# Adding each gather to its ring slot inside the transfer, and a new order of the first loads, in a two-layer graph network on one core

## Chip, cores and metric

The kernel runs on one core of one Trainium2 chip. The metric is the time of one execution on the device in microseconds. Three runs of the kernel before gave 1845.7, 1829.43 and 1834.47 us; the median is 1834.47 us. The profile is of one further execution.

## What is computed

The reference passes 1250 nodes of 512 features through two graph layers over the same 40,000 edges, sorted by destination. All of it is fp32. Cut to what matters:

```python
# layer 0: attention over edges, then a feed-forward net
h  = layer_norm(x, ln1_g, ln1_b)
xl, xr = h @ Wl, h @ Wr
e  = einsum(leaky_relu(xl[src] + xr[dst], 0.2), att)      # 8 heads
alpha = segment_softmax(e, dst)
x1 = x + segment_sum(alpha * xl[src], dst) + gat_bias
u  = x1 + gelu(layer_norm(x1, ln2_g, ln2_b) @ W1 + b1) @ W2 + b2
x2 = layernorm(x + u)
# layer 1: edge messages, then two matrix products with batch norm
msg  = relu(x2[src] + edge_attr @ W_e + b_e)              # edge_attr: 40000 x 64
aggr = segment_sum(msg, dst)
h    = silu(bn(((1 + eps) * x2 + aggr) @ V1 + c1))
out  = layernorm(x2 + silu(bn(h @ V2 + c2)))
```

The change touches `msg`, the edge messages of layer 1, and the loads and the first LayerNorm at the start of layer 0.

## The kernel before, in words

Nodes lie in 10 tiles of 128 rows (`NT = 10`) and 20 windows of 64 destination rows (`NW = 20`). Edges are cut into 176 groups of 256 (`NG = 176`), each group belonging to one window, and each group into two tiles of 128 edges: 352 tiles (`T = 352`). The five instruction streams are written out by hand and meet only at semaphores, so the order within each engine is the order of its Python loop. There is no scheduler.

**Start.** SyncE (SP) loads `x` in parts (`x_tiles`), with the two weight matrices `Wlr` between the first part and the others. VectorE (DVE) takes the statistics of the first three node tiles (`x_stats(0, 3)`), adds eps to the variance (L988), ScalarE (ACT) takes the square root (`root`, L598), DVE the reciprocal (L991). Then DVE prepares the parameters (`constants`), among them the row `att_bc`, which ACT's queue loads by a broadcast to 128 partitions (L579), and normalizes the first rows into `zt` (L1006). TensorE (PE) transposes them (L1414), ACT scales them into `hT` (L604), and PE multiplies with both weight matrices (L1437), 16 recorded matmuls for each node tile. The ten tiles follow one another in this way. Results go to `xl_sb`, which SP stores to the table `xl_tab` in HBM (`store_left`, L329), and to `xr_hi`/`xr_lo`, which SP moves into `xr_tab` (`move_right`, L336). Each has two buffers. GpSimd (POOL) clears buffers with memsets (L472 to L475), the largest being `acc` with 5980 elements on each partition (L475). After the loads of `x` SP also issues one copy of all 40,000 edge rows, 10 MB, from the input into the padded table `ea_pad` (L323); it stands ahead of every `store_left` and `move_right` on SP's queue.

**Attention** follows, with a gather of `xl_tab` rows for each edge tile (L512), then the feed-forward net with 1250 x 2048 x 512 products twice.

**Edge messages.** For group G and its tiles t = 2G and 2G + 1 of 128 edges:

- SP loads the group's edge features, 256 rows of 64, into `ea_g` (`edge_features`, L403), four groups ahead.
- ACT takes their high part (`edge_hi`, L738), DVE their low part (`edge_rest`, L1211). PE transposes both (`edge_T`, L1621), ACT copies the result out (`edge_T` of ACT, L743). PE multiplies it with the two parts of the edge weights (`edge_project`, L1631) into one of four PSUM banks (`pr_bank`). It waits for `t_ready` of tile t - 4, which frees the bank.
- POOL gathers 128 rows of 512 floats of `x2_tab` by `src_idx` into slot t % 24 of the ring `rows2` (L557). It waits for `ag2_done` of tile t - 24 (the slot is free) and for `t_ready` of tile t - 6 (`LEAD = 6`).
- DVE waits for the gather and for the projection and adds the PSUM bank to the slot (`project_rows`, L1244); this sets `t_ready`.
- ACT waits for `t_ready` and applies Relu in place (`rectify_rows`, L754); this sets `m2_ready`.
- PE waits for `m2_ready` and multiplies the slot with a one-hot matrix of the destinations (`sum_messages`, L1641), which DVE has built (`window_onehot`, L1216). DVE adds the sum of a group to its window in `acc2` (`add_window`, L1227).

In iteration G of its loop PE does `edge_T(G + 2)`, `edge_project` of tiles 2G + 2 and 2G + 3, and `sum_messages` of tiles 2G and 2G + 1. The names in the profile leave the digits out: `rows` is also `rows2`, `acc` also `acc2`, `x_tab` is `x2_tab`.

## Time and profile before

| | us |
|---|---|
| median of three runs (1829.43 to 1845.7) | 1834.47 |
| the profiled execution | 1845.09 |
| its span, first to last instruction | 1843.1 |
| of it the start, 0 to 113 | 113 |
| attention, 113 to 770 | 657 |
| normalization and feed-forward net, 770 to 1079 | 309 |
| edge messages, 1079 to 1683 | 604 |
| last two products and output, 1683 to 1843 | 160 |

The profiled execution took 2 us more than its span. In the rows below an engine's busy time is the time in which it worked on recorded instructions; "idle before" is the gap ahead of an instruction, with what ended it. "Issue" means that the engine waited for nothing that the profile shows, and "remote" that the releaser is not seen. PE's records are marked where they are issued, and their ends are modelled. PEclk is the granted TensorE clock as a share of full speed.

### The profile page before, as it was taken

How to read it: one execution, taken by the hardware profiler on the slowest of the kernel's cores; microseconds unless marked ns; L12 is line 12 of the kernel's file. 1: busy time of each engine (PE TensorE's matmuls, PEld its weight loads, DVE VectorE, ACT ScalarE, POOL GpSimd, SP SyncE). 2: the span in 40 equal slices, each digit the busy share in tenths (PEclk: the TensorE clock that was granted, in tenths of full speed). 3: DMA queues.
4: the chain of work that ended last, by engine and by line, in shares of the span. 5: the costliest groups of instructions: out<-in, count | busy, mean ns of one | idle time of the engine just before them, and what ended most of it. 6: DMA issues, size and time to landing. Idle time of an engine off the chain costs nothing.

```text
span 1843.1 us, 31436 instructions
## 1 busy us (share of the span) xinstructions
PE 1575.2 (85%) x9848; PEld 940.9 (51%) x9848; DVE 1032.4 (56%) x2046; ACT 812.4 (44%) x1804; POOL 799.2 (43%) x777
## 2 busy tenths in 40 slices
PE   6867999999899999799999977877777777778996
PEld 3335667667667667444444733434334344444554
DVE  6425788777787777840000446656566565664314
ACT  2215666666566666332020124544455454454322
POOL 4043666666676676400000035555555555552000
PEclk9978999998899999899999989899899998989998
DMA  9665676676677666410000356666666666662001
GB/s 312 174 185 142 190 205 194 201 208 189 183 205 201 197 195 184 182 57 1 0 0 0 86 153 202 184 183 186 184 185 181 173 176 170 171 176 70 0 0 56
DMA packets 153075, 273.86 MB, mean 149 GB/s; under 512 B 66106, under 2 KB 93138, under 8 KB 152208
## 3 DMA queue, kind: packets, MB, share of 16 engines
q0 software_dynamic: 56784, 188.63, 35.5%
q1 hardware_dynamic: 95632, 82.49, 15.7%
q8 instruction: 81, 1.33, 0.3%
q14 instruction: 82, 0.67, 0.1%
q10 hardware_dynamic: 496, 0.74, 0.1%
HBM read 255.55 MB, written 18.92 MB: 149 GB/s over the span
## 4 chain that ended last, share of the span: by engine, by line
PE 69%; another core or an unknown queue 10%; DVE 5%; issue 5%; DMA 4%; ACT 4%; POOL 1%; DVEq 1%; ACTq 0%; SPq 0%; POOLq 0%
PE ps L1631 8%; PE ps L1596 7%; PE ps L1641 7%; PE ps L1612 7%; PE ps L1503 7%; PE ps L1458 6%; PE ps L1450 6%; PE ps L1469 5%; PE ps L1699 4%; PE ps L1679 4%; PE ps L1621 2%; PE ps L1437 2%; ACT rows L754 2%; DMA gat<-xl_tab,src_idx 2%
## 5 line engine op out<-in xcount | busy, mean ns | idle before, releaser
L512 POOL DMA_INDIRECT gat<-xl_tab,src_idx x352 | 405.2, 1151 | 281.3 <-issue 81.6
L557 POOL DMA_INDIRECT rows<-x_tab,src_idx x352 | 338.6, 962 | 261.3 <-DVE rows L1244 123.1
L1244 DVE TENSOR_TENSOR rows<-rows,ps 128x512 f32<-128x512 f32 x352 | 240.6, 684 | 219.2 <-remote 105.2
L1641 PE MATMUL ps<-rows,onehot 128*64 128x256 f32 x1408 | 228.2, 432 | 128.3 <-ACT rows L754 102.2
L640 ACT ACTIVATE zr<-ps 128x512 f32<-128x512 f32 x352 | 196.9, 600 | 185.9 <-PE ps L1458 139.3
L754 ACT ACTIVATE rows<-rows 128x512 f32<-128x512 f32 x352 | 222.5, 632 | 63.3 <-DVE rows L1244 50.2
L1089 DVE TENSOR_TENSOR gat<-gat 128x1024 f32<-128x1024 f32 x176 | 203.8, 1219 | 57.3 <-ACT gat L650 46.3
L1450 PE MATMUL ps<-ident_r,gat_r 128*128 128x128 f32 x1408 | 181.0, 252 | 57.5 <-ACT zr L640 30.4
L1641 PEld LDWEIGHTS ps<-rows,onehot 128*64 128x64 f32 x1408 | 85.3, 146 | 250.6 <-ACT rows L754 123.7
L1450 PEld LDWEIGHTS ps<-ident_r,gat_r 128*128 128x128 f32 x1408 | 154.7, 147 | 86.5 <-issue 42.6
L743 ACT CAST eaT<-ps 128x256 fp32r<-128x256 f32 x176 | 65.5, 372 | 268.9 <-remote 130.8
L1458 PE MATMUL ps<-ot,xr_now 128*128 128x256 f32 x704 | 175.8, 333 | 1.4 <-issue 1.4
L1503 PE MATMUL ps<-gat,onehot 128*64 128x260 f32 x1408 | 166.3, 388 | 1.0 <-DVE gat L1089 0.7
L1631 PE MATMUL ps<-We_hi,eaT 128*128 128x512 f32 x352 | 162.0, 460 | 0.0
L1631 PE MATMUL ps<-We_lo,eaT 128*128 128x512 f32 x352 | 148.0, 420 | 0.0
L1596 PE MATMUL ps<-hT,W_sb 128*128 128x512 f32 (+1 forms) x384 | 138.7, 519 | 1.7 <-DVE hT L1178 1.7
L1612 PE MATMUL ps<-W_sb,hid 128*128 128x512 f32 (+1 forms) x320 | 137.8, 592 | 0.0
L542 POOL TENSOR_TENSOR rstd<-rstd,exponent 128x1 f32<-128x1 f32 (+4 forms) x7 | 6.8, 976 | 293.3 <-DVE rstd L988 287.0
L1503 PEld LDWEIGHTS ps<-gat,onehot 128*64 128x64 f32 x1408 | 99.4, 138 | 57.4 <-issue 11.5
L1469 PE MATMUL ps<-zr,att_pad 128*32 128x256 f32 x1408 | 122.6, 406 | 6.6 <-issue 3.2
L634 ACT CAST xr_now<-xr_tab 128x512 fp32r x176 | 109.1, 621 | 34.7 <-issue 31.7
L727 ACT ACTIVATE hid<-ps,par 128x512 f32<-128x512 f32 (+1 forms) x48 | 29.2, 608 | 208.3 <-PE ps L1596 208.2
(282 smaller groups left out, 2062.6 us busy)
## 6 DMA issues: line engine op xcount, KB each, us to landing
rel_all<-rel_tab SPq DMA_DIRECT2D x176, 128.0 KB
ea_g<-ea_pad SPq DMA_DIRECT2D x176, 64.0 KB
ea_pad<-in_edge_attr_dram SPq DMA_DIRECT2D x1, 10000.0 KB, 34.3
gat<-xl_tab,src_idx POOLq DMA_INDIRECT x352
rows<-x_tab,src_idx POOLq DMA_INDIRECT x352
W_sb<-in_L_gnn_W_dram SPq DMA_DIRECT2D x4, 1024.0 KB, 13.8
W_sb<-in_L_gnn_W_dram SPq DMA_DIRECT2D x16, 256.0 KB, 5.1
pen<-pen_tab SPq DMA_DIRECT2D x176, 8.0 KB
```

The source lines that it names most:

```text
L512: g.indirect_dma_start(out=gat[:, ring_of(i, u), :], out_offset=None, in_=xl_tab[:, :], in_offset=bass.IndirectOffsetOnAxis(ap=src_idx[:, ...
L557: g.indirect_dma_start(out=rows2[:, t % RING, :], out_offset=None, in_=x2_tab[:, :], in_offset=bass.IndirectOffsetOnAxis(ap=src_idx[:, t:t ...
L754: a.activation(rows2[:, t % RING, :], rows2[:, t % RING, :], ACT.Relu).then_inc(S["m2_ready"], 1)
L1244: v.tensor_tensor(rows2[:, t % RING, :], rows2[:, t % RING, :], ps[:, pr_bank[t % 4], :], ALU.add).then_inc(S["t_ready"], 1)
L1450: tm.matmul(ps[:, at % Z_BANKS, c2 * CE + k * P:c2 * CE + (k + 1) * P].bitcast(FR), gat_r[:, ring_of(i, 2 * j + k), cp * HW + c2 * P:cp * ...
L1458: m = tm.matmul(ps[:, at % Z_BANKS, c2 * CE:(c2 + 1) * CE], xr_now[:, j, c * P:(c + 1) * P], ot[:, i % 2, j * CE:(j + 1) * CE], start=Fals ...
L1469: m = tm.matmul(ps[32 * j:32 * (j + 1), MISC, 0:CE], att_pad[:, c, :], zr[:, j, c, :], start=(c == 0), stop=False)
L1503: m = tm.matmul(ps[b * WD:(b + 1) * WD, 4 + j, 0:SW], onehot[:, i % 4, u, :], gat[:, ring_of(i, u), b * HW:b * HW + SW], start=(u % 2 == 0 ...
L1596: m = tm.matmul(ps[:, f1_bank[n % 4], 0:w], W1_sb[:, c, f * P:(f + 1) * P], hT[:, c, ch * D:ch * D + w], start=(c == 0), stop=(c == FC - 1))
L1612: m = tm.matmul(ps[0:r, 4 + t % 2, :], hid[:, f, (t - 4 * ch) * P:(t - 4 * ch) * P + r], W2_sb[:, f, :], start=(f == 0), stop=(f == F1 // ...
L1631: m = tm.matmul(ps[:, pr_bank[t % 4], :], eaT[:, G % 2, k * P:(k + 1) * P], tab[:], start=(part == 0), stop=(part == 1))
L1641: m = tm.matmul(ps[b * WD:(b + 1) * WD, SUM_BANK[G % 3], 0:SB], onehot2[:, G % 4, k, :], rows2[:, t % RING, b * SB:(b + 1) * SB], start=(k ...
```

## The change

It has two parts.

**Edge messages.** DVE no longer adds. It waits for the projection and for the slot (`ag2_done` of tile t - 24) and copies the PSUM bank into the ring slot. The gather then runs with `compute_op=ALU.add`: the transfer adds the gathered rows to what lies in the slot. POOL therefore waits for the copy (`t_ready` of the same tile) and, for the distance of six, for the Relu (`m2_ready` of tile t - 6) in place of the add. ACT waits for the gather. So that copies run ahead, Relu, sums and window adds lag by `FRONT = 5` groups, which is ten tiles, behind projections and copies in the loops of PE, ACT and DVE.

**Start.** The first square root is done by POOL as a power of -0.5, which gives the inverse root at once, as all later ones but two already are. Two of POOL's memsets stay ahead of the list gathers (`xl_sb`), and the three large ones and four small loads come behind them. DVE normalizes the first two tiles before `constants`, and the scaling of `att_bc` becomes a step of its own at t = 1. The copy of the edge rows is cut into ten pieces of 1 MB: nine follow one `move_right` each, the tenth stands behind the last load of the attention stage. The first two loads of `rel_all` are issued ahead of the last `store_left`.

```diff
+FRONT = 5
@@ SyncE
-            sp.wait_ge(S["w_in1"], 32)
-            for part in x_part:
-                sp.wait_ge(part, 16)
-            k = 320
-            sp.dma_start(ea_pad[0:E, :].rearrange("(a b) c -> a (b c)", a=k),
-                         ea.rearrange("(a b) c -> a (b c)", a=k)).then_inc(S["ea_pad_in"], 16)
+            def copy_edges(t):
+                part = slice(t * E // NT, (t + 1) * E // NT)
+                sp.dma_start(ea_pad[part, :].rearrange("(a b) c -> a (b c)", a=32),
+                             ea[part, :].rearrange("(a b) c -> a (b c)", a=32)).then_inc(S["ea_pad_in"], 16)
...
                 store_left(t)
                 move_right(t)
+                copy_edges(t)
...
+            destinations(0)
+            destinations(1)
             store_left(NT - 1)
-            destinations(0)
             move_right(NT - 1)
-            destinations(1)
...
+            copy_edges(NT - 1)
             sp.wait_ge(S["sc_done"], 2 * NB)
@@ GpSimd, start
+            inverse_root(rstd[:, 0:3])
             for s in range(2):
                 g.memset(xl_sb[:, s, :], 0.0).then_inc(S["cur_zero"], 1)
-            g.memset(pen[:], 0.0).then_inc(S["cur_zero"], 1)
-            g.memset(cur[:], 0.0).then_inc(S["cur_zero"], 1)
-            g.memset(acc[:], 0.0).then_inc(S["cur_zero"], 1)
...
+            g.memset(pen[:], 0.0).then_inc(S["cur_zero"], 1)
+            g.memset(cur[:], 0.0).then_inc(S["cur_zero"], 1)
+            g.memset(acc[:], 0.0).then_inc(S["cur_zero"], 1)
@@ GpSimd, edge messages
             for t in range(T):
-                if t >= RING:
-                    pool.wait_ge(S["ag2_done"], t - RING + 1)
+                pool.wait_ge(S["t_ready"], t + 1)
                 if t >= LEAD:
-                    pool.wait_ge(S["t_ready"], t - LEAD + 1)
-                    pool.sem_inc(S["gate"], 1)
+                    pool.wait_ge(S["m2_ready"], t - LEAD + 1)
+                pool.sem_inc(S["gate"], 1)
                 g.indirect_dma_start(
                     out=rows2[:, t % RING, :], out_offset=None, in_=x2_tab[:, :],
-                    in_offset=bass.IndirectOffsetOnAxis(ap=src_idx[:, t:t + 1], axis=0),
+                    in_offset=bass.IndirectOffsetOnAxis(ap=src_idx[:, t:t + 1], axis=0), compute_op=ALU.add,
                 ).then_inc(gath[t % RING], 16)
@@ ScalarE
             def rectify_rows(t):
-                act.wait_ge(S["t_ready"], t + 1)
+                act.wait_ge(gath[t % RING], gath_base[t % RING] + 16 * (t // RING) + 16)
...
-            for G in range(NG):
-                rectify_rows(2 * G)
+            for G in range(NG + FRONT):
+                if G >= FRONT:
+                    rectify_rows(2 * (G - FRONT))
                 if G + 2 < NG:
                     edge_T(G + 2)
-                rectify_rows(2 * G + 1)
+                if G >= FRONT:
+                    rectify_rows(2 * (G - FRONT) + 1)
@@ VectorE
-            x_stats(0, 3)
-            constants()
+            x_stats(0, 3, False)
...
             z_rows(0)
             z_rows(1)
+            constants()
...
             def project_rows(t):
-                dve.wait_ge(gath[t % RING], gath_base[t % RING] + 16 * (t // RING) + 16)
+                need(dve, S["ag2_done"], t - RING + 1)
                 dve.wait_ge(S["tw_done"], t + 1)
-                v.tensor_tensor(rows2[:, t % RING, :], rows2[:, t % RING, :], ps[:, pr_bank[t % 4], :], ALU.add).then_inc(S["t_ready"], 1)
+                v.tensor_copy(rows2[:, t % RING, :], ps[:, pr_bank[t % 4], :]).then_inc(S["t_ready"], 1)
@@ TensorE
-            for G in range(NG):
+            for G in range(NG + FRONT):
                 if G + 2 < NG:
                     edge_T(G + 2)
-                for t in range(2 * G + 2, min(2 * G + 4, T)):
+                for t in range(min(2 * G + 2, T), min(2 * G + 4, T)):
                     edge_project(t)
-                for t in range(2 * G, 2 * G + 2):
-                    sum_messages(t)
+                if G >= FRONT:
+                    for t in range(2 * (G - FRONT), 2 * (G - FRONT) + 2):
+                        sum_messages(t)
```

The order of instructions shows what moves. First PE at the head of the edge messages; L1621 is `edge_T`, L1631 `edge_project`, L1641 `sum_messages`. In the kernel before:

```order
996 L1621 MATMUL ps<-ident_r,ea_hl 128x128 x4
997 L1631 MATMUL ps<-We_hi,eaT 128x512
998 L1631 MATMUL ps<-We_lo,eaT 128x512
999 L1631 MATMUL ps<-We_hi,eaT 128x512
1000 L1631 MATMUL ps<-We_lo,eaT 128x512
1001 L1621 MATMUL ps<-ident_r,ea_hl 128x128 x2
1002 L1631 MATMUL ps<-We_hi,eaT 128x512
1003 L1631 MATMUL ps<-We_lo,eaT 128x512
1004 L1631 MATMUL ps<-We_hi,eaT 128x512
1005 L1631 MATMUL ps<-We_lo,eaT 128x512
1006 L1641 MATMUL ps<-rows_168,onehot_167 64x256 x4
```

In the kernel after the same lines are L1627, L1637 and L1647, and the first sum stands behind the projections of fourteen tiles (of four before):

```order
1026 L1627 MATMUL ps<-ident_r,ea_hl 128x128 x2
1027 L1637 MATMUL ps<-We_hi,eaT 128x512
1028 L1637 MATMUL ps<-We_lo,eaT 128x512
1029 L1637 MATMUL ps<-We_hi,eaT 128x512
1030 L1637 MATMUL ps<-We_lo,eaT 128x512
1031 L1647 MATMUL ps<-rows_168,onehot_167 64x256 x4
1032 L1627 MATMUL ps<-ident_r,ea_hl 128x128 x2
```

From there on the order within one group is as before: transposes, projections, sums. Only the sums belong to a group five earlier.

Second, ACT in the same place. Before, a Relu (L754) stands on either side of the copy of the transposed features (L743):

```order
1755 L743 CAST eaT<-ps 128x256
1756 L754 ACTIVATE rows_168<-rows_168 128x512
1757 L743 CAST eaT<-ps 128x256
1758 L754 ACTIVATE rows_168<-rows_168 128x512
1759 L738 CAST ea_hl<-ea_g 128x2x64
```

After, five groups of L742 (`eaT`) and L737 (`ea_hl`) come first, and then the same pattern with a Relu (L753) of ten tiles earlier:

```order
1763 L742 CAST eaT<-ps 128x256
1764 L737 CAST ea_hl<-ea_g 128x2x64
1765 L753 ACTIVATE rows_168<-rows_168 128x512
1766 L742 CAST eaT<-ps 128x256
1767 L753 ACTIVATE rows_168<-rows_168 128x512
1768 L737 CAST ea_hl<-ea_g 128x2x64
```

So a copy of `eaT` that waits for PE still holds up the Relu behind it.

Third, SP at the end of the start; L329 stores `xl`, L336 moves `xr`, L341 loads `rel_all`. Before:

```order
39 L329 DMA xl_tab<-xl_sb 128x528
40 L341 DMA rel_all<-rel_tab 128x256 x4
41 L336 DMA xr_tab<-xr_hi 64x512 x2
42 L336 DMA xr_tab<-xr_lo 64x512 x2
43 L341 DMA rel_all<-rel_tab 128x256 x4
44 L368 DMA pen<-pen_tab 8x256 x8
```

After, with a piece of the edge copy (L322) ahead:

```order
46 L322 DMA ea_pad<-in_edge_attr_dram 16x16000
47 L340 DMA rel_all<-rel_tab 128x256 x8
48 L328 DMA xl_tab<-xl_sb 128x528
49 L335 DMA xr_tab<-xr_hi 64x512 x2
50 L335 DMA xr_tab<-xr_lo 64x512 x2
51 L368 DMA pen<-pen_tab 8x256 x8
```

The loads of `rel_all` wait for nothing that the last tile produces, so they are issued while PE still works on it.

## Rows read from the trace of the kernel before

**Rows 1.** The page, sections 1 and 2: busy time, then 40 equal slices.

```profile
PE 1575.2 (85%) x9848; PEld 940.9 (51%) x9848; DVE 1032.4 (56%) x2046; ACT 812.4 (44%) x1804; POOL 799.2 (43%) x777
PE   6867999999899999799999977877777777778996
DMA  9665676676677666410000356666666666662001
GB/s 312 174 185 142 190 205 194 201 208 189 183 205 201 197 195 184 182 57 1 0 0 0 86 153 202 184 183 186 184 185 181 173 176 170 171 176 70 0 0 56
```

**Rows 2.** Windows by stage: us, then busy time (count) of each engine, clock, DMA.

```profile
core 0: us, PE busy (x) PEld busy (x) DVE busy (x) ACT busy (x) POOL busy (x), PEclk, DMA share, GB/s
1079.00:1683.00 604.00, 465.66 (x2466) 245.90 (x2467) 365.01 (x878) 296.32 (x700) 338.60 (x352) 0.91 0.64 180
...
1317.00:1358.00 41.00, 30.52 (x176) 15.91 (x174) 25.50 (x61) 20.50 (x50) 23.45 (x25) 1.00 0.68 195
```

**Rows 3.** Waits, 1079 to 1683 us: us in total, times, longest us.

```profile
ACT eaT L743 <- remote: 130.8, 39, 5.8
...
POOL rows L557 <- DVE rows L1244: 123.1, 74, 3.1
...
DVE rows L1244 <- remote: 105.2, 37, 5.3
...
POOL rows L557 <- PE ps L1641: 49.6, 45, 3.1
```

**Rows 4.** Timeline of a smooth group, 1302.4 to 1304.6 us: start, us, instruction.

```profile
1302.29 0.36 PE L1621 MATMUL ps<-ident_r,ea_hl 128*128 128x128 f32 x2
...
1303.30 0.69 DVE L1244 TENSOR_TENSOR rows<-rows,ps 128x512 f32<-128x512 f32 x1 [0.28 <-PE ps L1631]
...
1303.81 0.95 POOL L557 DMA_INDIRECT rows<-x_tab,src_idx  x1 [0.30 <-issue]
...
1304.59 0.28 PE L1621 MATMUL ps<-ident_r,ea_hl 128*128 128x128 f32 x1
```

**Rows 5.** DMA queues, 1079 to 1683 us: packets, MB, share of 16 engines' time.

```profile
q0 software_dynamic: 28160, 92.30, 53.1%
q1 hardware_dynamic: 49051, 15.92, 10.6%
```

**Rows 6.** DMA in 40 slices of 112 to 152 us.

```profile
DMA  7179999899999998777867778687787678400002
GB/s 278 58 255 273 180 237 185 224 303 324 353 382 348 309 389 279 220 190 220 232 224 199 211 199 245 215 237 169 211 245 237 199 207 211 169 0 0 0 0 77
```

**Rows 7.** Line L1259, a DVE copy out of PSUM: min/median/max ns.

```profile
L1259 DVE COPY hT<-ps x5: 690/691/692, 1683.1 to 1686.9; 128x512 f32<-128x512 f32 x5
```

**Rows 8.** Timeline of the start, 0 to 62 us: start, us, instruction.

```profile
7.61 5.07 POOL L475 MEMSET acc<- 128x5980 f32 x1
...
7.88 4.94 DVE L988 TENSOR_SCALAR rstd<-mv 128x3 f32<-128x3 f32 x1
...
14.82 1.46 DVE L1006 TENSOR_SCALAR zt<-x_t,mv,rstd 128x512 f32<-128x512 f32 x3
...
16.66 2.90 ACT L604 ACTIVATE hT<-ps,par 128x128 f32<-128x128 f32 x8 [3.61 <-PE ps L1414]
18.22 9.50 PE L1437 MATMUL ps<-Wlr,hT 128*128 128x512 f32 x16 [0.83 <-ACT hT L604]
18.94 2.71 DVE L998 BATCH_NORM_STATS2 stats<-x_t 128x6 f32<-128x512 f32 x4 [0.88 <-DMA x_t<-in_x_dram]
```

**Rows 9.** Timeline, 62 to 152 us: PE's matmul behind its long idle time.

```profile
61.14 8.52 PE L1437 MATMUL ps<-Wlr,hT 128*128 128x512 f32 x16 [8.73 <-ACT hT L604]
```

**Rows 10.** DMA issues by line, 20 to 60 us: KB each, median us to landing.

```profile
ea_pad<-in_edge_attr_dram SPq DMA_DIRECT2D x1, 10000.0 KB, 34.3
...
xr_tab<-xr_lo SPq DMA_DIRECT2D x4, 128.0 KB, 27.0
```

**Rows 11.** Line L542, POOL's power for an inverse root, 1055 to 1085 us.

```profile
L542 POOL TENSOR_TENSOR rstd<-rstd,exponent x2: 548/550/553, 1061.1 to 1074.8; 128x1 f32<-128x1 f32 x2
```

More of the change, by code:

```diff
@@ L452, in _ @@
             g.memset(half_of[:], 1.0).then_inc(S["gcol_in"], 1)
-            pool.wait_ge(S["cst"], 6)
+            g.memset(exponent[:], -0.5).then_inc(S["cst"], 1)
+            pool.wait_ge(S["cst"], 7)
             g.affine_select(out=ident[:], in_=ident[:], compare_op=ALU.is_equal, fill=0.0, base=0,
@@ L469, in _, with inverse_root @@
                             pattern=[[HB, 2], [32, LANES]], channel_multiplier=-1).then_inc(S["gcol_in"], 1)
+            roots = [0]
+            def inverse_root(o):
+                roots[0] += 1
+                pool.wait_ge(S["var_ready"], roots[0])
+                g.tensor_tensor(o, o, exponent[:, 0:o.shape[1]], ALU.pow).then_inc(S["root_ready"], 1)
+            inverse_root(rstd[:, 0:3])
             for s in range(2):
                 g.memset(xl_sb[:, s, :], 0.0).then_inc(S["cur_zero"], 1)
[L473 to L477 removed]
             pool.wait_ge(S["cols_ready"], 1)
@@ L487, in _ @@
                     ).then_inc(S["lists_in"], 16)
+            for t_, a in ((gb_bc, gat_bias), (b2_bc, b2), (be_bc, b_e), (epsc, eps)):
+                g.dma_start(t_[:], a.partition_broadcast(P)).then_inc(S["bc_in"], 16)
+            g.memset(pen[:], 0.0).then_inc(S["cur_zero"], 1)
+            g.memset(cur[:], 0.0).then_inc(S["cur_zero"], 1)
+            g.memset(acc[:], 0.0).then_inc(S["cur_zero"], 1)
             pool.wait_ge(S["bc_in"], 4 * 16)
@@ L577, in _ @@
                     act.dma_start(par_row[r0:r1, :], v.rearrange("(c p) -> c p", p=P)).then_inc(S["par_in"], 16)
-                    if j == 2:
-                        act.dma_start(att_bc[:], v.partition_broadcast(P)).then_inc(S["par_in"], 16)
                 else:
@@ L582, in _ @@
                                   v.rearrange("(c p) -> c p", p=P)).then_inc(S["par2_in"], 16)
+            act.dma_start(att_bc[:], PAR[2][1].partition_broadcast(P)).then_inc(S["par2_in"], 16)
             act.dma_start(src_pad[0:E].rearrange("(p f) -> p f", p=16),
@@ L606, in affine_T @@
                 i.then_inc(ready, 1)
-            root(rstd[:, 0:3])
             act.wait_ge(S["par_ready"], 1)
@@ L1041, in _ @@
                                     ALU.subtract).then_inc(S["xr_dve"], 1)
-                for at_, step in ((1, window_rows), (2, lane_masks), (3, more_parameters), (3, window_columns), (5, window_tables),
+                for at_, step in ((1, scale_att), (1, window_rows), (2, lane_masks), (3, more_parameters), (3, window_columns), (5, window_tables),
                                   (6, window_spread), (6, lists_in), (6, penalties), (7, lists_by_tile), (8, lane_rows),
@@ L1241, in project_rows @@
             def project_rows(t):
-                dve.wait_ge(gath[t % RING], gath_base[t % RING] + 16 * (t // RING) + 16)
+                need(dve, S["ag2_done"], t - RING + 1)
                 dve.wait_ge(S["tw_done"], t + 1)
-                v.tensor_tensor(rows2[:, t % RING, :], rows2[:, t % RING, :], ps[:, pr_bank[t % 4], :], ALU.add).then_inc(S["t_ready"], 1)
-            for G in range(NG):
-                project_rows(2 * G)
+                v.tensor_copy(rows2[:, t % RING, :], ps[:, pr_bank[t % 4], :]).then_inc(S["t_ready"], 1)
+            for G in range(NG + FRONT):
+                if G < NG:
+                    project_rows(2 * G)
                 if G and G + 2 < NG:
                     edge_rest(G + 2)
-                project_rows(2 * G + 1)
-                if G + 2 < NG:
-                    window_onehot(G + 2)
-                if G >= 2:
-                    add_window(G - 2)
+                if G < NG:
+                    project_rows(2 * G + 1)
+                if G >= FRONT and G - FRONT + 2 < NG:
+                    window_onehot(G - FRONT + 2)
+                if G - FRONT >= 2:
+                    add_window(G - FRONT - 2)
             add_window(NG - 2)
@@ L1650, in _ @@
                 edge_project(t)
-            for G in range(NG):
+            for G in range(NG + FRONT):
                 if G + 2 < NG:
                     edge_T(G + 2)
-                for t in range(2 * G + 2, min(2 * G + 4, T)):
+                for t in range(min(2 * G + 2, T), min(2 * G + 4, T)):
                     edge_project(t)
-                for t in range(2 * G, 2 * G + 2):
-                    sum_messages(t)
+                if G >= FRONT:
+                    for t in range(2 * (G - FRONT), 2 * (G - FRONT) + 2):
+                        sum_messages(t)
             pe.wait_ge(S["acc2_done"], NG)
```

30 lines of the change are left out of this document (12 added, 18 removed).

## Prediction

> **What bounds the kernel now.** I read the page first. PE is busy for 85% of the span, and its row of slices reads 9 almost throughout attention and the net (slices 5 to 23), 6 to 8 in the start (slices 1 to 4) and 7 or 8 in the edge messages, where DMA is busy again at 0.6 [rows 1]. So the two places that the change touches are those in which PE waits. The windows by stage give the edge messages 604 us for 352 tiles, 1.72 us each. PE is busy for 466 us of them, DVE for 365, POOL for 339, and the DMA engines for 0.64 of the time: nobody is full [rows 2]. The same pace holds where the granted clock is 1.0 (2.4 GHz) throughout: PE has 176 records in 41 us, at 14 a group (2466 over 176) that is 3.3 us a group [rows 2]. So the clock is not what costs most.
>
> The timeline of a smooth group shows what the loop can do. From one transpose to the next it takes 1304.59 - 1302.29 = 2.30 us, and POOL needs 0.95 + 0.30 us a gather, 2.5 us a group [rows 4]. The actual mean is 3.43. The waits say where the rest goes. ACT waits 39 times, 131 us, ahead of the copy of transposed features with no releaser in view, DVE 37 times, 105 us, ahead of the add. I read these as one event: PE reports its work late, for 3 to 5 us, and both stand still. POOL then waits 74 times, 123 us, for the add that frees its distance of six, and 45 times, 50 us, for a slot [rows 3]. The ring's wait chain passes the stall on to all engines, and POOL, which at 2.5 us a group is slower than the smooth loop, can't catch up.
>
> **Start: removed.** The timeline shows a DVE instruction on 3 numbers a partition that takes 4.94 us, from 7.88, beside POOL's memset of `acc` from 7.61 to 12.68 [rows 8]. The two end within 0.2 us of one another, and I read this as the memset holding DVE up. ACT's root, the reciprocal and `constants` follow before the first `zt` at 14.82, and PE's first product starts at 18.22 [rows 8]. After, this memset comes much later. I count anew: variance ready at 7.9 + 0.2; POOL's power 0.55 [rows 11], 8.7; two `zt` at 0.49 each, 9.7; PE's transposes beside `constants`, 1.1 us, 10.8; ACT's scaling of one tile, half of 2.90, 12.3. The first product starts at 12.3 in place of 18.2: -5.9 us. The bounds are 0, if the weights land late (they are queued ahead of the part of `x` that lands at 18.94 [rows 8]), and -6.
>
> **Start: the edge copy.** The one copy of 10 MB takes 34.3 us to land, and stores issued behind it take 27.0 us [rows 10], since it lies ahead of them. PE starves only at the end: it is idle for 8.73 us before 61.14 [rows 9], because two buffers for `xl` and `xr` cover the rest. Cut in ten, a piece takes 3.4 us of the 8.5 us of a node tile's product [rows 9], and is gone before the next store. That is -8.7 us, not -27. What is late next is PE itself, 16 records a tile without a gap. The tenth piece lands beside the end of attention: 0 to +3.4 us, I take +1. The earlier `rel_all` loads I cost at nothing: SP issues them under PE's last tile, and the gathers wait for the store of `xl_tab` behind them. `att_bc` is needed one step later and hides under PE's first products. The memsets moved behind the list gathers may now hold up a DVE operation by 5 us once; the `zt` rows are made two tiles ahead of PE, which covers it. Start together: -14.6 + 1 = -13.6 us.
>
> **Edge messages: DVE.** 352 adds at 0.69 us [rows 4] become 352 copies out of PSUM, which the nearest row gives 0.69 us [rows 7]. Nothing is saved in busy time. What changes is what the copy waits for: no longer a gather, so PE's banks are free at once, and copies run up to 14 tiles ahead. POOL gets a new wait for the copy, which ten tiles of lead cover; only the first gather pays it, +0.7 us. Behind POOL's waits stand all later gathers. In place of the add, POOL's distance of six now waits for the Relu. ACT has the copy of `eaT` ahead of each second Relu as before, so a late report of PE still stops ACT, but POOL has six gathers in flight by then and loses less than the 123 us of [rows 3].
>
> **Edge messages: the transfer.** This price decides. No row shows an accumulating transfer. A plain gather takes 53.1% of 16 engines for 604 us over 352, 0.91 us, and the other queue, 10.6%, adds 0.18 a tile [rows 5]. The lower end is 0.91: the slot is read while the row comes from HBM. The upper end is twice that, 1.82: two reads one after the other with every gap of today doubled. Between them, a gather moves 92.30 MB / 352 = 0.26 MB [rows 5], and engines that have a full queue reach 389 GB/s [rows 6], which is 0.67 us; twice is 1.35. A queue that bounds is full, so this row is the nearest, and I take 1.35. With 0.18 that is 1.53 us a tile, 539 us for the stage, still under 604.
>
> What the trace shows are copying gathers alone, at 0.91 us of all engines [rows 5]. The Trainium skill, in Collectives: The Full Stack, section "The bandwidth ceiling: the fold count and why AG ≠ RS ≠ AR", says that an add in the transfer needs two source reads on the same ring and was measured at a ratio of 1.93. By it the gather costs 0.91 x 1.93 = 1.76 us, the stage 352 x 1.94 = 682 us (an estimate by that page) and the kernel about 1900. It is one form of the first rival below; no row here shows such a transfer.
>
> POOL's instruction takes 0.95 us and its period is 1.25 [rows 4]; with two addresses to write for three it could take up to 1.9. I take it as unchanged, and it starts to bound from 1.3 us on.
>
> **The sum.** The stage can't be faster than DMA's 539, and is 604 if late reports of PE rule it alone. I take the middle, 570: -34 us. Together -34 + 0.7 - 13.6 = -46.9 us. The profiled execution took 1845.1 us, 10.6 above the median of 1834.5; so 1798 for such an execution and 1788 for the median.
>
> **Rivals.** First, DMA becomes the bound and the kernel slower. The place is the gather, the price 2 x 0.91 + 0.18 = 2.00 us a tile, 704 us, +100 in place of -34: 1834.5 + 100 + 0.7 - 13.6 = 1922. It makes the kernel slower from a gather of 1.58 us on ((604 + 12.9) / 352 - 0.18). For it speaks that today's 0.91 already holds gaps which latency makes and a second read would make again; against it the 389 GB/s of [rows 6]. 30%, and 2% for more than twice.
>
> Second, the edge stage stays at 604. PE's reports come late whatever DVE does; ACT's and PE's orders within a group are unchanged; or POOL's instruction grows to 1.4 us, which gives the same 1.7 us a tile. Then only the start is won: 1834.5 - 12.9 = 1822. For it speaks that the two waits without a releaser [rows 3] are not of the ring's making; against it the 173 us that POOL waits beside them. 16%.
>
> Third, the lead absorbs the late reports, the slot's read costs nothing, and PE's 466 busy us with some waits set the stage, about 500: 1718. Against it, PE would have to be busy for 93% of the time. 6%.
>
> My forecast, 1788, has 46%, with 1765 to 1815 as its own range. A measurement of this kernel tells about 1% from no change. Faster by more is the forecast and the third rival, 52%; the same is the second, 16%; slower the first, 32%. Over all cases the range is 1745 to 1925, which leaves out the third rival and the far tail of the first.
>
> **What would show it.** In the profile after: the first L1437 at about 12.3 us, no idle time of 9 us before another, and attention beginning near 99 us in place of 113. In the edge stage: a stage of 570 us, DMA at 0.85 to 0.95, the software queue at about 80% of the time, POOL's instruction near 0.95 us, POOL waiting for the Relu, and ACT's waits without a releaser still there. It is wrong in its main step if the queue's share over 352 tiles gives more than 1.58 us a gather, if DMA is at 1.0 with ACT waiting for gathers, or if the stage keeps 604 us with POOL idle for PE's sake.

## The result and the profile after

The change made the kernel slower: 1893.9 us against 1842.2 us, medians of ten runs each on one chip, a ratio of 1.028 (95% interval 1.026 to 1.031). The forecast was a gain of 46.9 us, and the loss is 51.7 us. The profiled execution took 1901.9 us, its span is 1899.8 us: 56.7 us more than the span before.

The windows of the kernel after, by stage (us, then busy time and count of each engine, granted clock, DMA share, GB/s):

```profile
0.00:105.00 105.00, 85.15 (x254) 40.97 (x254) 60.89 (x167) 29.15 (x63) 20.90 (x38) 0.99 0.77 240
105.00:762.00 657.00, 583.34 (x5830) 427.46 (x5830) 483.69 (x731) 388.97 (x881) 414.38 (x358) 0.92 0.69 197
762.00:1073.00 311.00, 300.19 (x844) 146.85 (x844) 66.47 (x119) 51.18 (x99) 19.82 (x16) 0.98 0.09 26
1074.00:1734.00 660.00, 475.95 (x2450) 236.73 (x2449) 370.74 (x873) 302.13 (x699) 544.68 (x352) 0.93 1.01 165
```

To compare the edge stage over many kernels I measure it from the start of the first edge gather to the start of the last Relu: 1079.5 to 1679.8 us before, 600.3 us. The same two lines after are:

```profile
L558 POOL DMA_INDIRECT rows<-x_tab,src_idx x352: 1532/1541/1667, 1074.6 to 1727.3; - x176
L753 ACT ACTIVATE rows<-rows x352: 624/630/636, 1086.8 to 1733.6; 128x512 f32<-128x512 f32 x176
```

That is 659.0 us. The account of the 56.7 us: the first edge gather comes 4.9 us earlier, the edge stage is 58.7 us longer, and what follows the last Relu takes 166.2 us in place of 163.3 (+2.9).

The durations in POOL's line (shortest, median, longest) are the ones to see. Its instruction takes 1541 ns, the shortest 1532, where the gather before took 0.95 [rows 4]. With the same gap of 0.30 us between two of them POOL issues one in 1.85 us, and 352 times that is 651 of the 659 us. The waits of the kernel after, 1080 to 1740 us (us in total, times, longest):

```profile
ACT rows L753 <- DMA rows<-x_tab,src_idx: 328.5, 325, 3.7
...
POOL rows L558 <- issue: 78.6, 258, 0.3
...
POOL rows L558 <- DVE rows L1248: 24.6, 73, 2.6
...
POOL rows L558 <- ACT rows L753: 5.7, 18, 0.5
```

ACT waits for nearly every gather. POOL waits for almost nobody: "issue" here is the 0.30 us gap, and its 91 waits for DVE and ACT, 30 us in all, are for the most part the same gap under another name. Of the two waits without a releaser that stood at 131 and 105 us before [rows 3] nothing is left in this view. But the DMA share is 1.01, and the queues of 1074 to 1734 us (packets, MB, share of 16 engines' time) show the second suspect:

```profile
q0 software_dynamic: 50688, 92.30, 89.6%
q1 hardware_dynamic: 48888, 15.78, 11.0%
```

An adding gather takes 0.896 x 660 / 352 = 1.68 us of all 16 engines, against 0.91 before; it is 144 packets in place of 80, with the same bytes [rows 5]. With 0.2 us for the other queue that is 1.89 us a tile. So the profile alone doesn't say whether POOL or the engines set the pace. Experiment e3 does.

The start, in the chain that ended last (start us, us, what):

```profile
8.40 0.89 POOL rstd L478
...
9.31 1.22 DVE zt L1010
...
10.58 1.13 PE ps L1420 x4
...
11.80 1.28 ACT L604
...
13.09 1.51 ACT hT L604 x4
...
14.65 10.18 PE ps L1443 x16
```

The memset no longer holds DVE up, the first product comes at 14.65 us instead of 18.22 [rows 8]. The last two steps of ACT have the same line: the 1.28 us of L604 are the load of ScalarE's function table, which the square root used to bring in earlier. Later in the start:

```profile
88.93 5.08 DMA rel_tab<-rel
94.02 0.35 SPq L340
...
97.44 0.43 SPq L340
...
97.97 6.82 DMA xl_tab<-xl_sb
...
105.68 1.24 POOL gat L522
```

The last product ends at 97.6 us, 15.0 us earlier than before (112.6). But SP issues the eight loads into `rel_all` first (L340), and the last store of `xl_tab`, for which the first attention gather waits, takes 6.82 us to land behind them. The first attention gather starts at 105.7 us; before it was 114.3.

### The profile page after: what moved, and what is told of

The parts are those of the page before. It is cut to its first block, busy times and chain, and to the rows that moved or that the text cites. A ratio compares the mean times of both kernels' runs of the same rounds, so it can differ in the third digit from the quotient of the medians.

```text
span 1899.8 us, 31423 instructions
## 1 busy us (share of the span) xinstructions
PE 1593.6 (84%) x9848; PEld 937.8 (49%) x9848; DVE 1035.5 (55%) x2045; ACT 819.3 (43%) x1804; POOL 1009.0 (53%) x778
## 4 chain that ended last, share of the span: by engine, by line
PE 52%; DMA 32%; issue 4%; ACT 4%; DVE 3%; POOL 2%; another core or an unknown queue 2%; SPq 1%; ACTq 0%; DVEq 0%; POOLq 0%
DMA rows<-x_tab,src_idx 29%; PE ps L1602 7%; PE ps L1509 7%; PE ps L1618 7%; PE ps L1464 6%; PE ps L1456 6%; PE ps L1475 4%; PE ps L1706 4%; PE ps L1686 4%; PE ps L1443 3%; DMA gat<-xl_tab,src_idx 2%; ACT zr L639 1%; ACT rows L753 1%; PE ps L1479 1%
## 5 line engine op out<-in xcount | busy, mean ns | idle before, releaser
L558 POOL DMA_INDIRECT rows<-x_tab,src_idx x352 | 544.7, 1547 | 115.1 <-issue 78.9
L1647 PE MATMUL ps<-rows,onehot 128*64 128x256 f32 x1408 | 239.3, 427 | 181.2 <-ACT rows L753 177.0
L753 ACT ACTIVATE rows<-rows 128x512 f32<-128x512 f32 x352 | 221.9, 631 | 329.7 <-DMA rows<-x_tab,src_idx 328.5
L1248 DVE COPY rows<-ps 128x512 f32<-128x512 f32 x352 | 240.9, 685 | 28.2 <-PE ps L1637 26.5
L1647 PEld LDWEIGHTS ps<-rows,onehot 128*64 128x64 f32 x1408 | 79.2, 143 | 329.4 <-ACT rows L753 217.6
L1215 DVE TENSOR_TENSOR ea_hl<-ea_g,ea_hl 128x128 fp32r<-128x128 f32 x176 | 51.3, 291 | 215.0 <-ACT ea_hl L737 211.8
L478 POOL TENSOR_TENSOR rstd<-rstd,exponent 128x1 f32<-128x1 f32 (+5 forms) x8 | 7.7, 964 | 296.7 <-DVE rstd L992 290.1
L1637 PE MATMUL ps<-We_hi,eaT 128*128 128x512 f32 x352 | 161.4, 458 | 0.0
L1637 PE MATMUL ps<-We_lo,eaT 128*128 128x512 f32 x352 | 147.8, 420 | 0.0
L1509 PEld LDWEIGHTS ps<-gat,onehot 128*64 128x64 f32 x1408 | 98.9, 138 | 58.4 <-issue 12.9
```

What stands on the lines that cost most here:

```text
L558: g.indirect_dma_start(out=rows2[:, t % RING, :], out_offset=None, in_=x2_tab[:, :], in_offset=bass.IndirectOffsetOnAxis(ap=src_idx[:, t:t ...
L753: a.activation(rows2[:, t % RING, :], rows2[:, t % RING, :], ACT.Relu).then_inc(S["m2_ready"], 1)
L1248: v.tensor_copy(rows2[:, t % RING, :], ps[:, pr_bank[t % 4], :]).then_inc(S["t_ready"], 1)
L1509: m = tm.matmul(ps[b * WD:(b + 1) * WD, 4 + j, 0:SW], onehot[:, i % 4, u, :], gat[:, ring_of(i, u), b * HW:b * HW + SW], start=(u % 2 == 0 ...
L1637: m = tm.matmul(ps[:, pr_bank[t % 4], :], eaT[:, G % 2, k * P:(k + 1) * P], tab[:], start=(part == 0), stop=(part == 1))
L1647: m = tm.matmul(ps[b * WD:(b + 1) * WD, SUM_BANK[G % 3], 0:SB], onehot2[:, G % 4, k, :], rows2[:, t % RING, b * SB:(b + 1) * SB], start=(k ...
```

## Experiments

One table for all. The ratio is against runs of the kernel before on the same chip, with its 95% interval. The next columns come from one profiled execution: start of the first attention gather, the edge stage as defined above, and the granted clock from the execution's row of cores. A ratio rests on 4 to 12 runs of the changed kernel. The chips differ (the kernel before has medians of 1842 to 1861 us on them), so an expectation in microseconds is to be read by its ratio.

| kernel | ratio | first attention gather | edge stage | clock |
|---|---|---|---|---|
| before | 1 | 114.3 | 600.3 | 0.935 |
| after | 1.028 (1.026 to 1.031) | 105.7 | 659.0 | 0.937 |
| e1 start alone | 0.996 (0.993 to 0.998) | 105.7 | 605.6 | 0.936 |
| e2 after, plain gather | 0.998 (0.995 to 1.000) | 105.5 | 603.0 | 0.933 |
| e3 after, half the columns | 1.025 (1.022 to 1.027) | 103.7 | 658.7 | 0.948 |
| e4 after, tiny memset | 1.026 (1.024 to 1.029) | 105.4 | 664.7 | 0.948 |
| e5 e1, store first | 0.992 (0.989 to 0.995) | 100.4 | 607.8 | 0.937 |
| e6 e1, table early | 0.993 (0.990 to 0.995) | 102.6 | 606.5 | 0.937 |
| e7 e2, lead of 10 | 0.993 (0.990 to 0.996) | 103.5 | 596.4 | 0.936 |
| e8 e2, half the columns | 0.992 (0.989 to 0.995) | 104.0 | 599.8 | 0.934 |
| e9 e5 and e6 | 0.993 (0.990 to 0.996) | 98.9 | 605.1 | 0.937 |
| e10 every other gather adds | 0.972 (0.969 to 0.975) | 104.6 | 562.3 | 0.954 |
| e11 e1, one edge copy | 1.000 (0.998 to 1.003) | 118.0 | 604.6 | 0.932 |
| e12 e9, lead of 10 | 0.992 (0.990 to 0.994) | 99.1 | 616.6 | 0.933 |
| e13 e9, memset of 256 | 0.973 (0.970 to 0.977) | 99.0 | 577.3 | 0.941 |
| e14 e9, memset of 384 | 0.966 (0.963 to 0.969) | 99.3 | 556.6 | 0.956 |
| e15 e9, memset of 512 | 0.984 (0.980 to 0.988) | 98.0 | 591.0 | 0.961 |
| e16 e2, memset of 384 | 0.971 (0.967 to 0.975) | 105.9 | 560.8 | 0.959 |
| e17 before, memset of 384 | 0.977 (0.975 to 0.980) | 117.7 | 559.7 | 0.955 |

Six of them leave out a part of the result and stand only for their time: the gathers without addition of e2, e7, e8, e10 and e16 overwrite the projection (in e10 for every other tile), and e3 and e8 fetch half of the columns. The first attention gather scatters: the nine kernels with the start of the kernel after, unrepaired and with the cut copy, have it between 103.5 and 105.9 us.

**e1, the start alone.** The start of the kernel after, with the edge stage of the kernel before (its `project_rows`, `rectify_rows`, gather loop and PE loop).

> The changed kernel with the edge stage of the kernel before (plain gather, VectorE adds, Relu and sums in the same group's turn); so only the edits of the start are left. The profile of the changed kernel has its last store of layer-2 rows 6.3 us earlier than before, so theory 'start worth 6 us, edge stage costs 60 and its drain 3': 1842.2 - 6 = 1836 us (1832 to 1840), ratio 0.997. Rival 'the start's edits gain nothing that lasts': 1842, ratio 1.000. Rival 'the whole 15 us of the earlier first product come through': 1827.

Measured 0.996: the start's edits gain 0.4%, some 8 us. The whole 15 us would be 0.992, which the interval just excludes.

**e2, a plain gather in the changed loop.**

```diff
-  ...IndirectOffsetOnAxis(ap=src_idx[:, t:t + 1], axis=0), compute_op=ALU.add,
+  ...IndirectOffsetOnAxis(ap=src_idx[:, t:t + 1], axis=0),
```

> The changed kernel with the addition taken out of the gather alone: copies ahead, lag of five groups and all waits stay, the gather overwrites the copied projection (which is thus left out of the result). Theory 'the adding gather is the cost' (by POOL's instruction of 1.54 us or by the transfer's 1.68 us of the 16 engines): instruction back at 0.95 us, POOL's period 1.25 us, stage from 663 us to 440-560, kernel 1680 to 1790 us. Rival 'the loop's new order is the cost' (copies, lag, waits): stage stays near 663, kernel 1890.

The first theory was half right. The adding gather is the whole loss (0.998 against 1.028), but the stage came back only to 603.0 us, not to 440 to 560. So the changed loop, with copies ten tiles ahead and five groups of lag, has nothing to give once the gather is plain again. It still has the waits without a releaser in view, which I read as products that PE reports late (the waits of e2, 1080 to 1680 us):

```profile
POOL rows L558 <- ACT rows L753: 179.2, 119, 3.6
ACT eaT L742 <- remote: 146.4, 45, 4.8
...
DVE rows L1248 <- remote: 97.7, 34, 4.1
```

**e3, half the columns.** POOL or the transfer?

```diff
-  out=rows2[:, t % RING, :], out_offset=None, in_=x2_tab[:, :],
+  out=rows2[:, t % RING, 0:D // 2], out_offset=None, in_=x2_tab.rearrange("n (h d) -> (n h) d", h=2),
```

The index stays as it was, so these are 128 rows of 256 out of a table with twice as many rows, and not the wanted halves.

> The changed kernel, its adding gather fetching and adding 256 columns of each of the 128 rows instead of 512 (the other half of the sum is left out): same count of rows, half the bytes. Theory P 'POOL's instruction paces': it stays at 1.54 us and the period at 1.85, stage 650-663 us, kernel 1880 to 1894, with the DMA share falling from 1.0 to 0.6-0.8. Theory D 'the 16 engines' transfer time paces': transfer 1.68 -> about 0.85-1.1 us, stage 450-560 us, kernel 1680 to 1790.

The source line of the gather and the window of the stage in e3:

```profile
L558 POOL DMA_INDIRECT rows<-x_tab,src_idx x352: 1531/1540/1666, 1073.0 to 1727.3; - x176
```

```profile
1073.00:1732.00 659.00, 469.32 (x2449) 230.97 (x2447) 369.14 (x872) 299.95 (x697) 547.89 (x352) 0.95 0.61 95
```

Theory P holds: the engines went from 1.01 to 0.61, POOL's instruction stayed at 1540 ns and the stage at 658.7 us. POOL's instruction is enough by itself to give the stage its length. Nor is it transfers in flight, or their packets (144 for a gather in both kernels), that stretch it, for the first adding gather of the kernel after, with no other edge gather ahead of it, is as long already (timeline of the kernel after):

```profile
1074.62 1.66 POOL L558 DMA_INDIRECT rows<-x_tab,src_idx  x1 [5.55 <-DVE rows L1248]
```

Whether the full transfer, at 1.89 us a tile, would be enough too if POOL were faster, no run here shows.

**e4, more work for POOL.**

```diff
+                need(pool, S["tiny_done"], t)
+                g.memset(exponent[:, 7:8], -0.5).then_inc(S["tiny_done"], 1)
                 pool.sem_inc(S["gate"], 1)
```

> The changed kernel with one tiny POOL memset (128x1) ahead of each gather. Theory P 'POOL's instruction paces': every gather comes later by the memset and its gap, guessed 0.1 to 0.25 us, times 352: +35 to +90 us over the changed kernel, 1930 to 1985. Theory D 'the transfer paces': POOL has the slack only if it was waiting for the queue: +0 to +10 us, 1894 to 1904.

The stage grew by 5.7 us: not the 35 or more of theory P, and within the 0 to 10 of theory D, which e3 refutes. So it was P's guess that a memset adds its whole time that was wrong. The source line of the memset and the timeline of POOL show why (e4, the latter 1400 to 1406 us):

```profile
L558 POOL MEMSET exponent<- x352: 98/697/722, 1072.6 to 1730.8; 128x1 f32 x176
```

```profile
1400.18 1.55 POOL L560 DMA_INDIRECT rows<-x_tab,src_idx  x1 [0.19 <-POOL exponent L558]
1401.14 0.70 POOL L558 MEMSET exponent<- 128x1 f32 x1
1402.03 1.55 POOL L560 DMA_INDIRECT rows<-x_tab,src_idx  x1 [0.19 <-POOL exponent L558]
```

The memset's record of 0.70 us begins 0.96 us into the gather, beside it, and ends 0.11 us after it. The shortest of these memsets takes 98 ns, so I read its work as lying in the gap of 0.30 us between two gathers. The period stays at 1.85. What fills the last 0.6 us of an adding gather's record, POOL's own work or a wait inside the instruction, no view shows. A gap in front of an instruction isn't always free to be added to.

**e5 and e6, two repairs of the start**, each on e1: the last store ahead of the loads into `rel_all`, and a square root on one column ahead of ScalarE's first wait, which loads the table early.

```diff
+            store_left(NT - 1)
             destinations(0)
-            destinations(1)
-            store_left(NT - 1)
             move_right(NT - 1)
+            destinations(1)
```

```diff
+            act.wait_ge(S["cstv"], 1)
+            a.activation(bnsc[:, 0:1], ones[:, 0:1], ACT.Sqrt)
             act.wait_ge(S["par_ready"], 1)
```

> The kernel of e1 (start changed, edge stage of before) with the last store_left issued ahead of the eight loads into rel_all, as in the kernel before. In the changed kernel's trace that store was ready to go at 96.6 us, was issued at 97.97 behind the loads and took 6.82 us to land, where the kernel before took about 2. Theory 'the moved loads cost the start 4 to 6 us': first attention gather near 101 us instead of 105.7, kernel 4 to 6 us below e1, ratio to before 0.992 to 0.994. Rival 'the landing is slow because of the tenth parts of ea_pad that run beside it': first gather at 104 to 106, no difference from e1 (0.996).

> The kernel of e1 with one 128x1 square root of ScalarE ahead of its first wait, so that the table load of 1.28 us that stands at 11.80 us between the transposes and hT is done while ScalarE waits. Theory 'the table load is what kept the first product from 12.3 to 13 us': first product 1.3 us earlier than e1's, at about 13.3, and the second table load at 16.3 gone; kernel 1 to 3 us below e1. Rival 'something else is late there': first product unchanged at 14.6, time as e1.

Both mechanisms hold as far as the chains show. The one that ended last in e5:

```profile
95.69 3.84 DMA xl_tab<-xl_sb
...
100.41 1.04 POOL gat L522
```

and in e6, with no table load ahead of `hT`:

```profile
11.73 1.51 ACT hT L605 x4
...
13.29 8.74 PE ps L1442 x16
```

The store goes at 95.69 us instead of e1's 97.95 and lands in 3.84 us instead of 6.88; the first gather is 5.3 us ahead of e1's. The landing isn't scatter: with the loads ahead of the store it takes 5.9 to 8.0 us wherever the chain of a kernel passes through it, with the store ahead 3.4 to 3.8 (e5, e9, e12). The first product of e6 is 1.26 us earlier. That its first gather is 3.1 us ahead of e1's lies, beyond these 1.3 us, within the scatter. In the times each is 0.3% below e1, with overlapping intervals.

**e7 and e8, what bounds the plain loop.** On e2: `LEAD = 10`, and half the columns as in e3.

> The kernel of e2 (plain gather in the changed loop; the projection is overwritten and so left out) with LEAD 10 instead of 6: a gather waits for the Relu of ten tiles before, not six. Theory 'the plain loop at 1.71 us a tile is bound by the six tiles of lead' (POOL waited 179 us for Relu in e2): period falls to 1.3 to 1.5 us, stage 460 to 530, kernel 1750 to 1785. Rival 'it is bound by PE, whose products are reported late now and then' (ACT and DVE waits of 244 us without a releaser in e2): stage stays at 590 to 603, kernel 1840 to 1855, POOL's wait for Relu merely goes over to its wait for VectorE's copy.

> The kernel of e2 with each plain gather fetching 256 of the 512 columns (half the bytes; the rest of the message is left out). It separates what the transfers do to the plain loop: theory 'PE's late products bind': stage stays at 580 to 603, kernel 1835 to 1855. Theory 'the transfer's 7 us from issue to use bind through the lead': latency falls by 2 us, stage to 480 to 540, kernel 1760 to 1790. POOL's instruction shows whether its length goes by the bytes: 0.95 us if by rows, 0.6 to 0.8 if by bytes.

Late products were what both expectations had against the lead and the bytes, and the stages, 596.4 and 599.8 us, are where that puts them. A lead of 10 or half of the bytes (DMA share 0.38 in e8) wins 7 us at most. The ratios are 0.5% below e2's, with intervals that just meet. I took this for a bound of 1.70 us a tile in PE's late products, and for a hard one. e10 refuted that.

**e9, both repairs; e12, the same with a lead of 10.**

> Start of the changed kernel with both repairs (store of e5, early table load of e6) and the edge stage of the kernel before. From e5's trace (first attention gather 100.4 us) and e6's (first product 1.26 us earlier): first attention gather at 98 to 99.5 us against 114.3 before, 15 to 16 us earlier, and ratio 0.989 to 0.992 if the attention stage keeps it. Rival 'the attention stage gives most of it back, as it did in e5 and e6' (there the gather was 5.3 and 3.1 us ahead of e1's, the edge stage not at all): ratio 0.993 to 0.996.

> The kernel of e9 with LEAD 10 instead of 6 in its plain edge stage. e7 against e2 had a stage of about 597 us against 603 for LEAD 10 against 6. Theory 'the lead is worth 3 to 6 us': ratio 0.002 to 0.004 below e9's. Rival 'it is within the scatter': as e9 within 0.002.

The first gather of e9 is 15.4 us earlier than before, as expected, yet the ratio is no better than e5's or e6's. In its profile attention takes 620.9 us from first to last gather against 617.1 before; over all kernels of the table this stretch is 612 to 629 us, so I can't say where the rest goes. The lead is within the scatter: e12's stage is longer, its ratio the same.

**e11, the edge copy in one piece**, on e1.

> The kernel of e1 with the ten parts of the edge copy put back as the one copy of 10 MB of the kernel before, behind the waits for weights and x. My prediction gave 8.7 us to this part. Theory 'the cut copy is what ends the 8.73 us wait': the wait for products' operands near 60 us comes back and the first attention gather comes 5 to 9 us later than e1's 105.7, ratio 1.000 against e1's 0.996. Rival 'the earlier first product alone moved it': no wait, gather near 106.

PE's timeline in e11:

```profile
61.62 10.21 PE L1440 MATMUL ps<-Wlr,hT 128*128 128x512 f32 x16 [12.62 <-ACT hT L605]
```

The wait is back, and longer than the 8.73 us of [rows 9], since PE comes to it sooner. The first attention gather is at 118.0 us, 12.3 later than e1's and not 5 to 9, and the gain is gone from the time. The cut copy is the part of the start that pays.

**e10, every other gather adds.**

```diff
+                adds = dict(compute_op=ALU.add) if t % 2 == 0 else {}
-  ...axis=0), compute_op=ALU.add,
+  ...axis=0), **adds,
```

> The changed kernel with the addition in every other gather only (the odd tiles' projections are overwritten and left out). POOL's period is then (1.85 + 1.25) / 2 = 1.55 us a tile, less than the 1.70 of every plain loop. Theory 'the stage takes the larger of POOL's 1.85 and a bound of 1.70 that is elsewhere': stage at 595 to 605 us, kernel as e1 and e2, ratio 0.993 to 1.000, DMA share about 0.8. Rival 'the adding gather also lengthens the stage in another way (its packets crowd the loads of edge features, its landing comes later)': 620 to 640 us, ratio 1.005 to 1.02.

Neither. The stage takes 562.3 us, less than any loop so far with plain gathers only, at a mean period of POOL of 1.59 us (1627.3 - 1069.7 over 351):

```profile
L559 POOL DMA_INDIRECT rows<-x_tab,src_idx x352: 972/1324/1668, 1069.7 to 1627.3; - x176
```

So 1.70 is no bound. What does a plain loop do otherwise? A stretch of e9, whose edge stage is that of the kernel before (windows, columns as above):

```profile
1122.00:1128.00 6.00, 5.54 (x34) 2.85 (x32) 3.97 (x10) 2.76 (x7) 4.48 (x6) 1.00 0.70 191
1128.00:1133.00 5.00, 0.52 (x4) 0.29 (x4) 1.04 (x3) 1.48 (x4) 1.71 (x2) 0.84 0.60 178
1133.00:1137.00 4.00, 4.00 (x16) 2.19 (x14) 2.95 (x8) 1.86 (x5) 2.31 (x3) 0.50 0.44 109
```

and its timeline there:

```profile
1127.24 0.65 PE L1646 MATMUL ps<-rows,onehot 128*64 128x256 f32 x4
...
1127.82 0.95 POOL L559 DMA_INDIRECT rows<-x_tab,src_idx  x1 [0.30 <-issue]
1129.07 0.95 POOL L559 DMA_INDIRECT rows<-x_tab,src_idx  x1 [0.30 <-issue]
...
1131.52 0.37 ACT L745 CAST eaT<-ps 128x256 fp32r<-128x256 f32 x1 [5.17 <-remote]
```

POOL issues one gather in 1.25 us, PE is busy for 92% of six microseconds at a granted clock of 1.00 (2.4 GHz), then ACT waits 5.17 and DVE 4.61 us with no releaser in view, and for 4 us after that PE's clock is 0.50 (1.2 GHz). Such a wait of ACT comes 36 times in the stage, though not always so clearly: in the six microseconds ahead of one PE's busy share is 0.90 in the median (0.49 to 1.00), and in the four behind it the clock is 0.78 in the median (0.50 to 1.00). The waits of e9, 1068 to 1674 us:

```profile
ACT eaT L745 <- remote: 122.4, 36, 5.2
DVE rows L1249 <- remote: 112.2, 38, 4.6
```

I formed a new theory, that the pace of the gathers is the cause, and tested it by pacing them with a memset that computes nothing.

**e13 to e16, paced gathers.** Three sizes on e9, one on e2, each into a buffer (`gb_bc`) that nobody reads any more:

```diff
+                need(pool, S["filled"], t)
+                g.memset(gb_bc[:, 0:384], 0.0).then_inc(S["filled"], 1)
                 pool.sem_inc(S["gate"], 1)
                 g.indirect_dma_start(
```

> The kernel of e9 (both repairs of the start, plain edge stage of before) with a POOL memset of 128x256 ahead of each edge gather: from the POOL rows (0.31 us for such a memset, 0.95 + about 0.2 for the gather) POOL cannot issue faster than one in 1.46 us. Theory 'pace': fewer late products of PE, stage 352 x 1.46 to 1.60 = 514 to 565 us, ratio 0.955 to 0.98. Rival 'the adding transfer or the lag made e10 fast': stage stays 595 to 605, ratio 0.990 to 0.996.

> As e13 with a memset of 128x384 (0.42 us): POOL's shortest period 1.56 us, the pace of e10. Theory 'pace': stage 549 to 570 us with waits without a releaser nearly gone, granted clock of the stage up from 0.90 to 0.95 or more, ratio 0.965 to 0.98. Rival: 0.990 to 0.996.

> As e13 with a memset of 128x512 (0.52 us): shortest period 1.66 us. Theory 'pace': 352 x 1.66 = 584 us, ratio 0.982 to 0.988, slower than e14, with the stage even and the clock at 0.95 or more. Rival: stage 600 to 620, ratio 0.992 to 1.003.

> The kernel of e2 (changed loop, plain gather, the projection overwritten and left out) with the same memset of 128x384 ahead of each gather. Theory 'pace': stage 549 to 565 us against e2's 603, ratio 0.970 to 0.980, close to e10's 0.972. Theory 'the adding transfer itself made e10 even': as e2, 0.993 to 0.998. If this is fast and e14 is not, the five groups of lag are what matters.

All four ratios came out where the theory of the pace had them. e13's stage, 577.3 us, is longer than its 514 to 565, and its waits, 1075 to 1653 us, say why: the waits without a releaser cost less than in e9 but are not gone. In e14, e15, e16 and e17 the view has no such row.

```profile
ACT eaT L747 <- remote: 98.6, 35, 5.0
DVE rows L1251 <- remote: 71.7, 29, 4.1
```

The stage in e9 and in e14, in windows:

```profile
1068.00:1674.00 606.00, 473.17 (x2452) 249.19 (x2452) 361.90 (x874) 297.33 (x699) 338.59 (x352) 0.90 0.64 180
```

```profile
1069.00:1626.00 557.00, 454.15 (x2452) 228.26 (x2452) 370.91 (x873) 314.88 (x699) 490.25 (x703) 0.97 0.72 195
```

The same 2452 matmul records, 49 us sooner, and the granted clock 0.97 instead of 0.90. From one gather to the next it takes 1.45, 1.55 and 1.65 us in the median of e13, e14 and e15. The first is still too fast, the last wastes time, and 1.55 is best of the three. e14, whose loop has neither the lag nor the addition, shows that neither is needed, and e16 that the pace does the same in the lagging loop. What is shown is that the slower pace of the gathers removes these waits. That dense work of PE brings them on is my reading and isn't shown: in e14 PE is still busy for 90% or more in one stretch of six microseconds in six, and no such wait follows.

**e17, the kernel before with this memset alone.**

> The kernel before with one POOL memset of 128x384 ahead of each edge gather, nothing else. If the pace alone does it: the stage from x_tab's last store to the last Relu 555 to 570 us instead of 603, ratio e14's 0.966 less the start's 0.993, that is 0.970 to 0.978. If it needs the edited start: 0.99 to 1.00.

The stage takes 559.7 us from the first gather to the last Relu, the ratio is 0.977, both as expected of the pace alone: one memset with its semaphore, and 2.3% off the kernel before. With the changed start and its two repairs (e14) it is 3.4%, and that version beats both kernels.

## Why the prediction was wrong

- **Start, first product: right in kind, 2.4 us off.** DVE's 4.94 us instruction now takes 0.17 us. But the first product came at 14.65 us, not at 12.3. My new count left out the table load of ScalarE, which e6 prices at 1.26 us, and took POOL's power for three numbers as that for one (0.55 us [rows 11]; it takes 0.89). The other 0.7 us lie in small gaps between engines and in the two `zt` (1.22 us where I had 0.98).
- **Start, the edge copy: right in kind, and the sum right by luck.** The idle time is gone, and e11 brings it back. PE's last product ends 15.0 us earlier, where I had summed 14.6 as 5.9 and 8.7. Measured they are 3.6 and 11.4. Beside the wait of 8.73 us two products became shorter. The one behind the wait went from 8.52 to 7.03 us: its stretch before, 61.1 to 69.7 us, has a granted clock of 0.83, and after, 57 to 65 us, it is 1.00. The last went from 8.83 to 7.13 us, which is no sure gain, for e3 with the same start has 8.83 again.
- **Start, "the earlier `rel_all` loads I cost at nothing": wrong.** They held up the last store of `xl_tab` by 2.3 us and stretched its landing by 3.0, which e5 measures: 5.3 us. I had looked at when SP issues them, not at what they do to the landing that is waited for. So 8.6 us of the 15 reach attention, and e1 gains 0.4%, some 8 us, not 13.6.
- **Edge stage, the transfer: mis-sized.** I took 1.35 us between 0.91 and 1.82; it is 1.68, 1.85 times the plain one. At half the columns it is 0.507 x 600 / 323 = 0.94 us (e3) against 0.267 x 600 / 349 = 0.46 (e8), twice; 323 and 349 are the gathers that fall into 600 us. I had chosen the 389 GB/s of [rows 6], which are from other transfers, over the plain gather's own 0.91 us [rows 5]; twice that, 1.82, was the nearer end. The Trainium skill (Collectives: The Full Stack, section "The bandwidth ceiling: the fold count and why AG ≠ RS ≠ AR") has a measured ratio of 1.93 between a collective that copies and one that adds; the 1.85 and the 2.0 of these traces lie on both sides of it.
- **Edge stage, "POOL's instruction ... I take it as unchanged": wrong, and the step that decides.** It went from 0.95 to 1.54 us. I had named 1.9 as possible and 1.3 as the point from which it binds, and then put the lower end into the sum. 352 x 1.85 = 651 us against my 570. e3 shows that this alone makes the stage as long as it is, and e2 that without the addition the loss is gone.
- **Edge stage, what the waits were worth: wrong the other way round.** I read 173 us of POOL's waits as partly to be won by a looser order. With a plain gather the looser order wins nothing (e2: 603.0 us). In that my second rival was right. But its reason, that late products come whatever is done, is wrong as well: the waits for them go when POOL is held at 1.55 us.
- **The rivals.** The first gave a slower kernel for the price of the transfer. The sign was right and its 1.82 us nearer than my 1.35, yet what e3 shows to bind is POOL's instruction, which I had placed under the second rival as a case in which nothing changes (1.4 us). At 1.54 us it is one of loss. The point from which the change loses, (604 + 12.9) / 352 = 1.75 us a tile, fits the loss at 1.86 and the gain of e10 at 1.59, but I had set only DMA against it and not POOL. The 1.58 us of a gather that I derived from it is 1.57.

## What to carry to other kernels

Before work is moved into a transfer, price the instruction that issues it as carefully as the transfer, for on an engine that issues 352 of them back to back every tenth of a microsecond becomes 35. When an edit takes waits away, look at what lands in the same queue ahead of the transfer that everyone waits for. And a loop in which no engine is full may be suffering from its bursts, which here was worth 2.3%: hold its fastest issuer at the pace that the loop can keep, by a few instructions that do nothing, and measure.

## What the runs showed of the hardware that I had not expected

- GpSimd's indirect gather of 128 rows takes 0.95 us whether a row is 2 KB or 1 KB, and 1.54 us with the addition, for both sizes. The plain one makes 80 packets (48 at half the row: 16795 for 349 gathers), the adding one 144 at either size (46311 for 323). The time of the 16 engines follows the bytes, the instruction doesn't.
- A POOL memset of 128x1 between two gathers hides in the gap of 0.30 us, and its record begins while the adding gather's still runs (e4). One of 128x384, 0.43 us, takes the period from 1.25 to 1.55 us, so 0.30 us of it show (e14).
- In the plain loop the granted clock of the stage is 0.90 to 0.91 (before, e1, e9) with PE busy for 77 to 78% of it; paced, it is 0.97 with PE busy for 82% (e14). In the stretch of e9 shown above the low clock follows the wait. What makes ACT and DVE wait 3 to 5 us there, PE itself or something between it and the semaphore, stays open: the traces show only who waits.
- In attention the same kind of gather loop runs at a clock of 0.92 with PE busy for 89% of the time. Whether pacing would help there was not tried.
